# Late attention: each stage of value sums issued in two visits, its denominators between two units of maxima

## The chip, the cores and the metric

The kernel runs on one core of a Trainium2 chip. The metric is the device time of one execution in microseconds (us); the figure for a kernel is the median of its runs.

## The reference, cut to what matters

The reference is a two-layer decoder on x of shape (4, 512, 128): ALiBi self-attention, cross-attention to 77 tokens, a mixture of experts, a second self-attention ("late" in the kernel), three rounds of slot attention with a GRU, and a quantised feed-forward layer. The change touches only the second self-attention, with 16 heads of 8 dimensions:

```python
Q = (content @ Wq).reshape(b, n, HEADS, HEAD_DIM)
K = (content @ Wk).reshape(b, n, HEADS, HEAD_DIM)
V = (content @ Wv).reshape(b, n, HEADS, HEAD_DIM)
scores = jnp.einsum('bqhd,bkhd->bhqk', Q, K) / math.sqrt(HEAD_DIM)
alpha = jax.nn.softmax(scores, axis=-1)
causal = jnp.tril(jnp.ones((n, n), dtype=bool))
alpha = jnp.where(causal, alpha, jnp.zeros((), dtype=alpha.dtype))
Y = jnp.einsum('bhqk,bkhd->bqhd', alpha, V).reshape(b, n, d)
```

The mask comes after the softmax. So the denominator of a query sums over all 512 keys, while the weighted values sum only over keys up to the query.

## The kernel before

Every engine has its own program, written out by hand, and the programs meet at semaphores. The program of TensorE (PE) sets the order of the work: an instruction that waits holds back everything behind it on its engine.

The late attention treats 16 groups, n = 32 to 47 (`LATE` = 32): 4 batch elements with 4 groups of 4 heads each. `step(n)` runs one group in four quarters j = 0 to 3. In each quarter PE works on several things at once:

- **Maxima** (`maxima`, L1591) of the group after this one: 16 units per group, 4 per quarter, one matmul of 32 rows (one head) by 512 columns for each. Its result goes to one of three PSUM banks, `ring_bank`. VectorE reduces it to the negated row maximum `Mneg` (L1151) and so frees the bank. The heads come in the order 2, 3, 0, 1.
- **Scores** (`scores`, L1623) of this group: 8 units of two heads, 2 per quarter, into `pair_bank`, which holds two units. ScalarE takes the exponential of each into `probs` (`exps`, L774) and frees it (`s_free`). POOL then cuts the diagonal block by the causal triangle into `diag` (L630).
- **Value sums** (`sum_values`, L1672): stage s adds key tile s (128 keys) to `sum_bank` once the exponentials of units 2s and 2s + 1 and their `diag` are there. Stage s is issued in the quarter after its scores: s = 3 of the group before in quarter 0, then s = 0, 1, 2. It has three parts, each a matmul for each of the four heads, in float32, with 128 rows and 9 columns of weights. `only_sum` adds the denominators for queries 0 to 128(s + 1), `Vzero` the values for the diagonal block out of `diag`, and `Vone` both for the later queries (none in stage 3). Each stage has 640 columns in all. Stage 0 starts with `start=True` and so overwrites the bank: it waits until ScalarE has copied the previous group's sums out (`take_sums`, L782, semaphore `sums_taken`). The stage's last matmul raises `pv_done`.
- **Ring work** in the same three banks: selection of Q (`select_q`) and K (`select_k`) for a later group, taken by ScalarE (L750, L757), the turn of the maxima (`turn_maxima`, L1606), which VectorE adds into `Qf` (L1160), the turn of the sums (`turn_sums`, L1681), which VectorE divides into `O`, and, in the first eight groups, the next batch element's projections (`bring`): tokens and queries in the group with i = 0, keys with i = 1, values with i = 2.

The order of bank uses is fixed ahead (`ring_order`, `bank_table`), and a use waits until its bank is free (`take_bank`). In a late quarter PE's order is: maxima unit 0, first scores unit, maxima units 1 and 2, second scores unit, K selection (j = 0) or turn of the maxima (j = 3), the value sums' stage, maxima unit 3, turn of the sums (j = 1), projections, and at the group's end the Q selection for three groups on. ScalarE's order in quarter 0 is: Q copy, two exponentials, K copy, copy of the sums.

Of the kernel before, what the change touches and what calls it, by code (L numbers as in the profile page):

```python
# [68 lines left out]
def group_of(n):  # L69

    return KINDS[n // GROUPS], n // NG % B, n % NG
# [22 lines left out]
def units_before(n):  # L94
    ph = KINDS[min(n // GROUPS, 2)]
    return UNITS_AT[ph] + (n - KINDS.index(ph) * GROUPS) * EXP_UNITS[ph]
# [132 lines left out]
def stages_of(kind, j):  # L229

    a = sum(EXP_CHUNK[kind][:j])
    z = a + EXP_CHUNK[kind][j]
    return range(a // 2, z // 2)
# [80 lines left out]
def decoder(nc, w_split, w_down, w_slots, w_quant, vecs, rows, x_in, ctx_in, pen_in, penT_in,  # L314
            k16, k32, kj, out):
    with ExitStack() as ctx:
        def sb(name, shape, dt=F32):
            return ctx.enter_context(nc.sbuf_tensor(name, shape, dt))

        def sem(name):  # L320
            return ctx.enter_context(nc.semaphore(name))
# [56 lines left out]
        half = sb("half", [P, B * T])  # L378
# [61 lines left out]
        sm = {n: sem(n) for n in names}  # L440
# [995 lines left out]
        def _(pe):  # L1436
# [197 lines left out]
            def sum_parts(ph, s):  # L1634

                parts = []
                for k, q0, c in key_stages(ph)[s]:
                    if ph != "late":  # L1640
                        parts.append(("one", k, q0, S, c))
                        continue
                    lo, hi = k * P, (k + 1) * P
                    parts += [("sum", k, 0, hi, 0), ("zero", k, lo, hi, 0)]
                    if hi < S:
                        parts.append(("one", k, hi, S, hi))
                return parts

            def sum_values(n, s):


                ph, b, i = group_of(n)
                units = EXP_UNITS[ph]
                parts = sum_parts(ph, s)
                if s == 0:

                    pe.wait_ge(sm["sums_taken"], 1 + n)
                    pe.wait_ge(sm["v_staged"], n + 1 if ph != "late" else 2 * (n + 1) - LATE)

                pe.wait_ge(sm["s_free"], CREDIT + units_before(n) + 2 * s + 2)  # L1660
                if ph == "late":
                    pe.wait_ge(sm["diag_ready"], (n - LATE) * units + 2 * s + 2)
                m = C if ph == "cross" else P
                for e, (weights, k, q0, q1, c) in enumerate(parts):
                    for g in range(GH):
                        w = {"one": Vone[0:m, i % 2, k, g, :], "zero": Vzero[0:m, i % 2, k, g, :],
                             "sum": only_sum[0:m]}[weights]
                        c0 = (g % 2) * S + c
                        pr = probs[0:m, (i * units + 2 * s + g // 2) % PROB_SLOTS[ph], c0:c0 + q1 - q0]
                        if weights == "zero":  # L1670
                            pr = diag[:, 2 * s + g // 2, g % 2, :]
                        mm = nc.tensor.matmul(sum_bank[32 * g:32 * g + DH + 1, q0:q1], w, pr,  # L1672
                                              start=(s == 0 and e == 0), stop=True, skip_group_check=True)
                mm.then_inc(sm["pv_done"], 1)

            def turn_sums(n):

# [33 lines left out]
            def step(n):  # L1711


                end = chain_end(n)
                first = n in (0, LATE)
                if group_of(n)[0] == "cross":
                    short_step(n)
                    return
                for j in range(4):


                    m, mj = (n + 1, j + 1) if j < 3 else (n + 2, 0)
                    side_by_side = group_of(n)[0] == "late"
                    if m < end:
                        maxima(m, mj, last=1)
                    scores(n, j, last=1)
                    if m < end:
                        maxima(m, mj, first=1, last=2)
                    if side_by_side and m < end:
                        maxima(m, mj, first=2, last=3)  # L1730
                    scores(n, j, first=1)
                    if j == 0 and n + 2 < end:
                        select_k(n + 2)
                    if j == 3 and n + 1 < end:
                        turn_maxima(n + 1)
                    if m < end and not side_by_side:
                        maxima(m, mj, first=2, last=3)

                    of = n if j else n - 1
                    done = [] if first and j == 0 else stages_of(group_of(of)[0], (j - 1) % 4)  # L1740
                    for s in done:
                        sum_values(of, s)
                    if m < end:
                        maxima(m, mj, first=3)
                    if j == 1 and not first:
                        turn_sums(n - 1)
                    for use in batch_work(n, j):
                        bring(use)
                if n + 3 < end:
                    select_q(n + 3)  # L1750
# [294 lines left out]
```

## Time and profile before

| | us |
|---|---|
| median of 3 runs | 937.64 |
| lowest and highest run | 934.11, 937.92 |
| profiled execution, its own time | 935.62 |
| its span | 933.5 |
| PE, DVE, ACT, POOL busy | 795.5, 668.4, 547.7, 339.3 |

The span runs from the first instruction to the last; the profiled execution's own time is 2.1 us more. PE is TensorE's matmuls, DVE is VectorE, ACT is ScalarE, POOL is GpSimd. A matmul's record runs from its start to its modelled end and is longer than the time until the next can start, so PE's busy time counts neighbours twice where they overlap. Matmuls on different rows of the array can carry the same start time.

### The profile page before, as it was taken

The page shows a single profiled execution, that of the slowest core. Times are in us where ns is not written, and L with a number is a line of the kernel's source. Part 1 is how long each engine was busy: PE and PEld are TensorE (multiplying, and loading weights), DVE is VectorE, ACT ScalarE, POOL GpSimd, SP SyncE. Part 2 cuts the span into 40 slices and gives each one's busy share as a digit, 9 for nine tenths or more (in the row PEclk, how much of TensorE's full clock was granted, in tenths as well). Part 3 has the DMA queues.
Part 4 walks back from the last instruction along what each step waited for, and adds up shares of the span by engine and source line. Part 5 has one row for each costly group of instructions (what it writes and reads, how often), then busy time and mean ns, then how long its engine had stood idle before and what let it go on. Part 6 is the DMA issues. An engine that isn't in the chain of part 4 may idle for free.

```text
span 933.5 us, 17734 instructions
## 1 busy us (share of the span) xinstructions
PE 795.5 (85%) x7042; PEld 405.9 (43%) x7045; DVE 668.4 (72%) x1513; ACT 547.7 (59%) x797; POOL 339.3 (36%) x422
## 2 busy tenths in 40 slices
PE   2799999998998888899999688878888869999555
PEld 0355555555555545556565323323333323343224
DVE  4877777776555647888888858888888824545697
ACT  3265655565666655544555166767768667668454
POOL 2434344432244554200000024445554640531654
PEclk9999999999999989999999759999999997999857
DMA  9100000001000000000000000000000000000001
GB/s 258 69 2 1 1 1 2 1 1 52 1 2 1 2 1 2 1 1 1 1 1 1 1 1 2 1 1 2 2 2 2 2 1 1 0 1 0 0 1 46
DMA packets 3905, 10.97 MB, mean 12 GB/s; under 512 B 1110, under 2 KB 1622, under 8 KB 3491
## 3 DMA queue, kind: packets, MB, share of 16 engines
q1 hardware_dynamic: 3824, 9.83, 3.3%
q8 instruction: 57, 0.93, 0.4%
q14 instruction: 24, 0.20, 0.1%
HBM read 8.78 MB, written 1.05 MB: 11 GB/s over the span
## 4 chain that ended last, share of the span: by engine, by line
PE 57%; DVE 22%; ACT 10%; issue 5%; POOL 4%; DMA 1%; SPq 0%; POOLq 0%; DVEq 0%; ACTq 0%
PE sum_bank L1672 14%; PE pair_bank L1446 9%; DVE Mneg L1151 9%; PE ring_bank L1446 8%; PE ring_bank L1591 8%; PE sum_bank L1446 5%; PE pair_bank L1623 3%; ACT probs L774 3%; POOL ex L569 2%; DVE stats L1005 2%; PE ring_bank L1681 2%; ACT O L725 2%; PE ring_bank L1606 1%; POOL probs L638 1%; PE pair_bank L1850 1%
## 5 line engine op out<-in xcount | busy, mean ns | idle before, releaser
L1151 DVE TENSOR_REDUCE Mneg<-ring_bank 128x1 f16<-128x512 f32 (+3 forms) x576 | 304.9, 573 | 69.5 <-PE ring_bank L1591 35.8
L774 ACT ACTIVATE probs<-pair_bank 128x1024 f32<-128x1024 f32 (+2 forms) x256 | 240.8, 970 | 84.9 <-PE pair_bank L1627 33.3
L630 POOL TENSOR_TENSOR diag<-probs,seen 128x256 f32<-128x256 f32 x128 | 93.5, 731 | 113.1 <-ACT probs L774 112.7
L584 POOL TENSOR_TENSOR probs<-Kf,c 128x2048 f16<-128x2048 f16 (+1 forms) x32 | 68.9, 2153 | 168.3 <-DVE Kf L1141 108.8
L1591 PE MATMUL ring_bank<-probs,Qr 128*128 128x77 f16 (+4 forms) x512 | 95.6, 253 | 15.0 <-DVE Mneg L1151 9.2
L1591 PE MATMUL ring_bank<-Kf,Qr 32*128 32x512 f16 x256 | 80.2, 407 | 32.4 <-DVE Mneg L1151 22.7
L1672 PE MATMUL sum_bank<-probs,Vone 128*9 128x128 f32 (+4 forms) x1024 | 92.7, 446 | 2.9 <-ACT probs L774 2.2
L538 POOL TENSOR_TENSOR rstd<-rstd,half 128x4 f32<-128x4 f32 x24 | 24.4, 1017 | 183.1 <-DVE rstd L1025 182.8
L832 ACT ACTIVATE probs<-pair_bank 128x512 f32<-128x512 f32 x72 | 42.6, 594 | 59.1 <-PE pair_bank L1446 59.1
L1623 PE MATMUL pair_bank<-Qf,probs 128*128 128x512 f16 (+4 forms) x320 | 74.0, 319 | 0.5 <-ACT probs L774 0.5
L1591 PEld LDWEIGHTS ring_bank<-probs,Qr 128*128 128x128 f16 x512 | 45.5, 98 | 56.2 <-issue 21.1
L1446 PE MATMUL sum_bank<-stage,probs 128*128 128x128 f16 x864 | 56.1, 223 | 9.4 <-DVE x L1252 8.3
L1591 PEld LDWEIGHTS ring_bank<-Kf,Qr 32*128 32x128 f16 x256 | 19.6, 91 | 99.4 <-DVE Mneg L1151 45.9
L1273 DVE TENSOR_TENSOR probs<-probs,pair_bank 128x512 f32<-128x512 f32 x72 | 48.5, 683 | 18.3 <-ACT probs L832 18.0
L1446 PEld LDWEIGHTS sum_bank<-stage,probs 128*128 128x128 f16 x864 | 51.8, 100 | 21.2 <-issue 17.7
L1623 PE MATMUL pair_bank<-Qf,Kf 32*128 32x512 f16 x256 | 57.1, 397 | 0.7 <-ACT probs L774 0.7
L1446 PE MATMUL pair_bank<-Qh,wh 128*128 128x512 f16 x144 | 54.6, 379 | 1.8 <-DVE probs L1273 1.8
L1446 PE MATMUL pair_bank<-Qh,wl 128*128 128x512 f16 x144 | 54.6, 379 | 0.0
L1446 PE MATMUL pair_bank<-Ql,wh 128*128 128x512 f16 x144 | 54.6, 379 | 0.0
L750 ACT ACTIVATE Qr<-ring_bank,zero_vec 128x512 f16<-128x512 f32 x32 | 21.9, 685 | 51.3 <-PE ring_bank L1446 51.3
L725 ACT ACTIVATE O<-x,shift,rstd 128x128 f32<-128x128 f32 x96 | 39.3, 487 | 19.6 <-POOL shift L540 17.7
L1672 PE MATMUL sum_bank<-probs,only_sum 128*9 128x512 f32 (+3 forms) x512 | 47.8, 446 | 3.2 <-POOL diag L630 2.0
(274 smaller groups left out, 1653.8 us busy)
## 6 DMA issues: line engine op xcount, KB each, us to landing
stage<-w_split_dram SPq DMA_DIRECT2D x1, 2304.0 KB, 16.2
w<-w_down_dram SPq DMA_DIRECT2D x1, 1152.0 KB, 5.2
x<-x_in_dram SPq DMA_DIRECT2D x4, 256.0 KB, 4.1
out_dram<-x SPq DMA_DIRECT2D x4, 256.0 KB, 2.1
c<-k_dram SPq DMA_DIRECT2D x1, 641.0 KB, 5.6
diag<-pen_in_dram SPq DMA_DIRECT2D x1, 616.0 KB
w<-penT_in_dram SPq DMA_DIRECT2D x1, 616.0 KB
we<-w_slots_dram SPq DMA_DIRECT2D x1, 576.0 KB, 18.1
```

The costliest lines, as they stand in the source:

```text
L538: nc.gpsimd.tensor_tensor(rstd[:, r], rstd[:, r], half[:, r], ALU.pow).then_inc(sm["rstd_done"], 1)
L584: nc.gpsimd.tensor_tensor(alone[:, n % NG, :, 0:kw], Kf[:, n % NG, 0:kw].unsqueeze(1).to_broadcast([P, GH, kw]), c16[:, K_HEAD:K_HEAD + GH ...
L630: nc.gpsimd.tensor_tensor(diag[:, u], probs[:, u].rearrange("p (r c) -> p r c", r=2)[:, :, k * P:(k + 1) * P], seen[:].unsqueeze(1).to_bro ...
L725: nc.scalar.activation(xn[:, b, t, :], x[:, b, t, :], ACT.Identity, scale=rstd[:, n:n + 1], bias=shift[:, n:n + 1]).then_inc(sm["xn_ready" ...
L774: nc.scalar.activation(probs[:parts, (i * units + u) % slots].rearrange("p (a b) -> p a b", a=2)[:, :, 0:width], pair[:, :, 0:width], ACT. ...
L832: nc.scalar.activation(silu[:, n % 2, :], pair_bank[:, use % 2, 0], ACT.Silu).then_inc(sm["silu_done"], 1)
L1151: last_part = nc.vector.tensor_reduce(Mneg[:, i % 2, t:t + tiles, 32 * g + M_ROW], bank[:, c:c + tiles * w].rearrange("p (t k) -> p t k", ...
L1273: nc.vector.tensor_tensor(hid[:, e % 3, h, :], silu[:, n % 2, :], pair_bank[:, use % 2, 1], ALU.mult).then_inc(sm["s_free"], 1)
L1446: last = nc.tensor.matmul(dst, lhsT, rhs, start=(n == 0), stop=(n == len(pairs) - 1))
L1591: end = nc.tensor.matmul(dst, Qr[rows_of(n, g), i, t * P:(t + 1) * P], keys_of(n, g)[:, 0:w], start=True, stop=(ph != "cross"))
L1623: end = nc.tensor.matmul(dst[:, c:c + S - q0], keys_of(n, g)[:, k * P:k * P + m], Qf[rows_of(n, g), i, q0:S], start=True, stop=(ph != "cro ...
L1672: mm = nc.tensor.matmul(sum_bank[32 * g:32 * g + DH + 1, q0:q1], w, pr, start=(s == 0 and e == 0), stop=True, skip_group_check=True)
```

## The change

`sum_values` gets an argument `half`. With 0 it issues only the first part of the stage (the `only_sum` matmuls), with 1 the other parts, with None all as before. In the late groups `step` calls it with 0 between maxima unit 1 and unit 2, and with 1 where the whole stage stood. The waits are divided too: `sums_taken` and `v_staged` (stage 0) go with the first part, `diag_ready` and the raising of `pv_done` with the second. The last group's stage 3, issued behind the last `step`, stays whole, as do the attentions of the other kinds.

```diff
-            def sum_values(n, s):
+            def sum_values(n, s, half=None):
...
-                parts = sum_parts(ph, s)
-                if s == 0:
+                parts = list(enumerate(sum_parts(ph, s)))
+                if half is not None:
+
+                    parts = parts[1:] if half else parts[:1]
+                if s == 0 and not half:
 
                     pe.wait_ge(sm["sums_taken"], 1 + n)
                     pe.wait_ge(sm["v_staged"], n + 1 if ph != "late" else 2 * (n + 1) - LATE)
 
                 pe.wait_ge(sm["s_free"], CREDIT + units_before(n) + 2 * s + 2)
-                if ph == "late":
+                if ph == "late" and half != 0:
                     pe.wait_ge(sm["diag_ready"], (n - LATE) * units + 2 * s + 2)
                 m = C if ph == "cross" else P
-                for e, (weights, k, q0, q1, c) in enumerate(parts):
+                for e, (weights, k, q0, q1, c) in parts:
...
-                mm.then_inc(sm["pv_done"], 1)
+                if half != 0:
+                    mm.then_inc(sm["pv_done"], 1)
...
                     if m < end:
                         maxima(m, mj, first=1, last=2)
+                    of = n if j else n - 1
+                    done = [] if first and j == 0 else stages_of(group_of(of)[0], (j - 1) % 4)
+                    split = side_by_side and group_of(of)[0] == "late"
+                    if split:
+                        for s in done:
+                            sum_values(of, s, 0)
                     if side_by_side and m < end:
                         maxima(m, mj, first=2, last=3)
                     scores(n, j, first=1)
...
-                    of = n if j else n - 1
-                    done = [] if first and j == 0 else stages_of(group_of(of)[0], (j - 1) % 4)
                     for s in done:
-                        sum_values(of, s)
+                        sum_values(of, s, 1 if split else None)
```

What this makes of PE's order, in a late group without projections. `ring_bank<-Kf,Qr` is a unit of maxima, `pair_bank<-Qf,Kf` a unit of scores (two heads). First the end of quarter 0 and most of quarter 1, before:

```order
L1591 MATMUL ring_bank<-Kf,Qr 128x512 x2
L1623 MATMUL pair_bank<-Qf,Kf 128x512 x2
L1446 MATMUL ring_bank<-Kh,c 128x512
L1446 MATMUL ring_bank<-Kl,c 128x512
L1672 MATMUL sum_bank<-probs,only_sum 9x512 x4
L1672 MATMUL sum_bank<-diag,Vzero 9x128 x4
L1591 MATMUL ring_bank<-Kf,Qr 128x512 x2
L1623 MATMUL pair_bank<-Qf,Kf 128x512 x2
L1591 MATMUL ring_bank<-Kf,Qr 128x512 x2
L1623 MATMUL pair_bank<-Qf,Kf 128x512 x2
L1672 MATMUL sum_bank<-probs,only_sum 9x128 x4
L1672 MATMUL sum_bank<-diag,Vzero 9x128 x4
```

The same place with the change:

```order
L1591 MATMUL ring_bank<-Kf,Qr 128x512
L1675 MATMUL sum_bank<-probs,only_sum 9x512 x4
L1591 MATMUL ring_bank<-Kf,Qr 128x512
L1623 MATMUL pair_bank<-Qf,Kf 128x512 x2
L1446 MATMUL ring_bank<-Kh,c 128x512
L1446 MATMUL ring_bank<-Kl,c 128x512
L1675 MATMUL sum_bank<-diag,Vzero 9x128 x4
L1591 MATMUL ring_bank<-Kf,Qr 128x512 x2
L1623 MATMUL pair_bank<-Qf,Kf 128x512 x2
L1591 MATMUL ring_bank<-Kf,Qr 128x512
L1675 MATMUL sum_bank<-probs,only_sum 9x128 x4
L1591 MATMUL ring_bank<-Kf,Qr 128x512
```

The 512-column denominators of stage 3 and the 128-column ones of stage 0 now stand ahead of maxima unit 2 and the second scores; the rest of each stage stands where it was.

Second place, quarter 3, up to the Q selection, before:

```order
L1591 MATMUL ring_bank<-Kf,Qr 128x512 x2
L1623 MATMUL pair_bank<-Qf,Kf 128x512 x2
L1606 MATMUL ring_bank<-c,Mneg 128x128 x4
L1672 MATMUL sum_bank<-probs,only_sum 9x384 x4
L1672 MATMUL sum_bank<-diag,Vzero 9x128 x4
L1672 MATMUL sum_bank<-probs,Vone 9x128 x4
L1591 MATMUL ring_bank<-Kf,Qr 128x512
L1446 MATMUL ring_bank<-Qh,c 128x512
L1446 MATMUL ring_bank<-Ql,c 128x512
```

The same place with the change:

```order
L1591 MATMUL ring_bank<-Kf,Qr 128x512
L1675 MATMUL sum_bank<-probs,only_sum 9x384 x4
L1591 MATMUL ring_bank<-Kf,Qr 128x512
L1623 MATMUL pair_bank<-Qf,Kf 128x512 x2
L1606 MATMUL ring_bank<-c,Mneg 128x128 x4
L1675 MATMUL sum_bank<-diag,Vzero 9x128 x4
L1675 MATMUL sum_bank<-probs,Vone 9x128 x4
L1591 MATMUL ring_bank<-Kf,Qr 128x512
L1446 MATMUL ring_bank<-Qh,c 128x512
L1446 MATMUL ring_bank<-Ql,c 128x512
```

The 384-column denominators of stage 2 have moved ahead of maxima unit 2, the second scores and the turn of the maxima (L1606). The other engines' orders and the DMAs are as before.

## Rows read from the trace of the kernel before

**Rows 1.** Page, section 2: TensorE's granted clock in 40 slices of 23.3 us

```profile
PEclk9999999999999989999999759999999997999857
```

**Rows 2.** Groups by line, 560 to 750 us: busy us, mean ns, idle before, releaser

```profile
L1151 DVE TENSOR_REDUCE Mneg<-ring_bank 128x1 f16<-128x512 f32 x220 | 140.7, 686 | 28.4 <-PE ring_bank L1591 28.2
```

**Rows 3.** One plain late group: us, then busy PE, PEld, DVE, ACT, POOL

```profile
588.88:601.89 13.01, 11.51 (x133) 4.24 (x132) 10.89 (x21) 9.42 (x12) 6.33 (x10) 1.00 0.00 1
```

**Rows 4.** Timeline of PE, same group: start, us, engine, line, operation, count, idle before

```profile
588.34 0.39 PE L1446 MATMUL ring_bank<-Kh,c 128*128 128x512 f16 x1
588.57 0.38 PE L1446 MATMUL ring_bank<-Kl,c 128*128 128x512 f16 x1
588.88 1.05 PE L1672 MATMUL sum_bank<-probs,only_sum 128*9 128x512 f32 x8
589.74 0.40 PE L1672 MATMUL sum_bank<-diag,Vzero 128*9 128x128 f32 x8
590.08 0.39 PE L1591 MATMUL ring_bank<-Kf,Qr 32*128 32x512 f16 x2
...
591.25 0.39 PE L1591 MATMUL ring_bank<-Kf,Qr 32*128 32x512 f16 x1 [0.44 <-DVE Mneg L1151]
...
591.57 0.41 PE L1672 MATMUL sum_bank<-probs,only_sum 128*9 128x128 f32 x8
591.79 0.40 PE L1672 MATMUL sum_bank<-diag,Vzero 128*9 128x128 f32 x8
...
592.77 0.38 PE L1591 MATMUL ring_bank<-Kf,Qr 32*128 32x512 f16 x1
...
593.94 0.87 PE L1591 MATMUL ring_bank<-Kf,Qr 32*128 32x512 f16 x2
...
596.22 0.38 PE L1591 MATMUL ring_bank<-Kf,Qr 32*128 32x512 f16 x1
597.13 0.38 PE L1591 MATMUL ring_bank<-Kf,Qr 32*128 32x512 f16 x1 [0.52 <-DVE Mneg L1151]
...
597.81 0.38 PE L1606 MATMUL ring_bank<-c,Mneg 128*128 128x128 f16 x4 [0.29 <-DVE Mneg L1151]
598.13 0.83 PE L1672 MATMUL sum_bank<-probs,only_sum 128*9 128x384 f32 x8
598.78 0.40 PE L1672 MATMUL sum_bank<-diag,Vzero 128*9 128x128 f32 x8
...
599.65 0.39 PE L1446 MATMUL ring_bank<-Qh,c 128*128 128x512 f16 x1
...
600.18 0.39 PE L1591 MATMUL ring_bank<-Kf,Qr 32*128 32x512 f16 x1
...
600.50 0.92 PE L1591 MATMUL ring_bank<-Kf,Qr 32*128 32x512 f16 x2
...
604.26 0.39 PE L1591 MATMUL ring_bank<-Kf,Qr 32*128 32x512 f16 x1 [0.44 <-DVE Mneg L1151]
```

**Rows 5.** Timeline of ScalarE, the quarter Q0 of the next group

```profile
600.88 1.93 ACT L774 ACTIVATE probs<-pair_bank 128x1024 f32<-128x1024 f32 x2
602.68 0.70 ACT L757 ACTIVATE Kf<-ring_bank,qconst 128x512 f16<-128x512 f32 x1
603.25 0.62 ACT L782 ACTIVATE sums<-sum_bank 128x512 f32<-128x512 f32 x1
```

**Rows 6.** Timeline of VectorE, the same group

```profile
590.50 2.49 DVE L1151 TENSOR_REDUCE Mneg<-ring_bank 128x1 f16<-128x512 f32 x4 [1.02 <-PE ring_bank L1591]
...
598.23 0.42 DVE L1160 TENSOR_TENSOR Qf<-ring_bank,Qr 128x512 f16<-128x512 f16 x1
598.57 0.68 DVE L1151 TENSOR_REDUCE Mneg<-ring_bank 128x1 f16<-128x512 f32 x1
599.75 0.69 DVE L1151 TENSOR_REDUCE Mneg<-ring_bank 128x1 f16<-128x512 f32 x1 [0.49 <-PE ring_bank L1591]
```

**Rows 7.** Timeline of PE, a group with keys projected, U2 of Q2

```profile
567.56 0.39 PE L1591 MATMUL ring_bank<-Kf,Qr 32*128 32x512 f16 x1 [0.99 <-DVE Kl L1034]
```

## The prediction

> **What bounds the kernel now.** I read the page first, for the clock: TensorE runs at full speed for most of the span, at half in the slice around 550 us [rows 1]. The change touches one stage, the late attention from 540 to 764 us, so the rest is read there, with the groups by line, the busy time of one group and the timeline of its engines. From 560 to 750 us there are 28.4 us in which VectorE idled ahead of a maxima reduction, nearly all of it waiting for PE's maxima matmul [rows 2], and one late group without extra work takes 13.01 us, of which PE's records cover 11.51, VectorE's 10.89 and ScalarE's 9.42 [rows 3]. None is full. What sets the 13.01 is a loop between PE's order and the three ring banks, which the timeline of that group shows [rows 4].
>
> A group has four quarters, Q0 to Q3. I call a quarter's four maxima units U0 to U3, its two pairs of score matmuls S0 and S1, and the value sums of stage s visit s. Now PE runs U0, S0, U1, U2, S1, visit, U3. In Q1, U2 starts at 591.25 after PE had idled 0.44 us: the three banks are full, and it needs the bank that the previous quarter's U3 filled. Visit 0 follows at 591.57, and U3 only at 592.77, so VectorE has nothing new during the visit: at a visit 3 it idles 1.02 us, and 0.49 in Q3 [rows 6]. U2 waits for VectorE, VectorE waits for U3, and U3 stands behind the 1.20 us visit. U2 starts at 591.25, 594.43 (row 593.94, two matmuls, ends 594.81; less 0.38), 597.13, 601.03 (the same way from row 600.50) and 604.26.
>
> **The change part by part.** The order shows only PE's stream changed: 63 rows more, one for each visit that is split (3 in the first late group, 4 in each of 15). No matmul is added or removed; each split visit's denominator matmuls move ahead of U2 and S1. I call them the first part. Three things have prices.
>
> *Length of the first part.* 128 columns take 0.22 us (591.57 to 591.79), 384 take 0.65 (598.13 to 598.78), 512 take 0.86 (588.88 to 589.74) [rows 4]; 256 I put between, at 0.43. A group so moves 2.16 us forward and takes it out of what stands before U3.
>
> *Price of a split.* PE changes from 32-row matmuls to 128-row ones and back. Two 512-column matmuls follow each other at 0.23 us (588.34, 588.57), but a visit starts 0.32 after U2 and S1, which start together (591.25, 591.57): 0.09 us in, and I take 0.10. The last 128 columns of visit 3 need 0.34 until U3 (589.74, 590.08) against 0.22: 0.12 out. A split costs 0.22 us of PE time, 63 of them 13.9 us. What covers it is the wait of U2 for its bank. TensorEngine Tiling of the Trainium skill (Key Properties) speaks against the change: a switch of the tiling mode drains TensorE. By a whole drain the next matmul would wait out U2's 0.39 us instead of 0.32, each way in would cost 0.17, and the 63 some 4 us more. The rows above show the smaller sum, and I go by them.
>
> *Waits.* The first part needs the exponentials of its stage, but not POOL's diag, which only the second part waits for. The first part of stage 0 also needs ScalarE's copy of the previous group's sums, because it overwrites the bank. Until now U2 and S1 of Q1 stood ahead of that wait; now they stand behind it, and VectorE and ScalarE behind them.
>
> I now carry one plain group through, from 591.25, with durations and waits from rows 4 to 6.
> - Q1 to Q2: visit 0 has lost 0.22, so U3 comes at 592.55. VectorE reduces it 0.22 earlier and U1, which waits for that bank, moves from 593.94 to about 593.75. The first part (0.43) runs from 594.07 and U2 starts 594.62, against 594.43: 0.19 late.
> - Q2 to Q3: U3 at 594.62 + 0.32 + 0.65 + 0.12 = 595.71. U1 waits for the reduction of U2: 596.04 instead of 596.22. First part 0.65 + 0.12 from 596.36: U2 at 597.13, unchanged.
> - Q3 to Q0: the turn of the maxima waits for VectorE's reduction of U0, some 0.26 earlier than before: 597.55 for 597.81. The rest of visit 2 is 256 columns, so U3 starts 597.87 + 0.43 + 0.12 = 598.42 instead of 598.13 + 1.20 = 599.33. The Q selection then waits for the bank of Q3's U2. VectorE reduces that behind Qf, which followed the turn by 0.42, and took 0.34 until U2's reduction of 0.68 [rows 6]: 597.55 + 0.42 + 0.34 + 0.68 = 598.99, and the selection starts about 599.08 instead of 599.65. That 0.57 is the largest gain. U0 follows 0.53 behind the selection as before, U1 now 0.20 behind U0, since the reduction of Q3's U3, which it waited for until 600.44, ends about 599.7: U1 at 599.81 for 600.50. But the first part is the longest, 0.86 + 0.12 from 600.13: U2 at 601.11 against 601.03, 0.08 late.
> - Q0 to Q1: visit 3 has 128 columns left and U3 comes 0.78 early, but this does not help, because ScalarE is now the last: S1 at 601.11, 0.44 to its exponential, 0.91 for that, 0.57 for the K copy and 0.61 for the sums [rows 5] end at 603.64; first part at 603.70, + 0.34, U2 at 604.04 against 604.26.
>
> A plain group takes 12.79 us instead of 13.01: **0.22 gained** from waits of several tenths, because the new wait is only just shorter than the old. Eight groups are plain: 1.8 us.
>
> Where a batch's projections stand in the ring, PE idles longer ahead of U2 and covers the first part and its switches altogether: 0.99 us in the first of the two keys groups [rows 7]. By the same steps Q1 to Q2 gains 0.22 there instead of losing 0.19, which later waits cut to a total of 0.48 for the group: 1.0 for two. The two values groups idle less there and I give them 0.4 each: 0.8. The group with tokens and queries gains in Q1 in the same way, but in Q0 the queries' halves already keep PE late and the longest first part comes on top: 0.2. The first late group starts at the 1.2 GHz clock (PEclk 5 in its slice [rows 1]), where each length doubles and PE has little idle: 0.3. At the end no maxima are left and S1 must arrive within one exponential (0.91); behind the first part it takes 0.39 + 0.22 + 0.22 to 0.86 us, which is late by 0 to 0.56 in the four stages, in sum 1.04, a part of it covered by ScalarE's other work: minus 0.4.
>
> Sum: 1.8 + 1.0 + 0.8 + 0.2 + 0.3 - 0.4 = 3.7 us. The profiled execution took 935.62, so 931.9; that execution lies 2.0 below the median of the three runs (937.64), against which the **forecast is 933.9 us**.
>
> The cost of a first part with its wait can't be read from any row. From above, if every split stood on the path: 13.9 us lost. From below, if VectorE never waited again: its 2.1 us idle in the plain group (13.01 - 10.89) times 15 groups, 32 us gained. I take the carried group, since each step of it starts from a row of the same group.
>
> **Rivals.**
> *VectorE becomes the bound.* If the smoother order removes half of the 2.1 us idle per group, 15 groups gain 16 us: 922. For it: the chain of Q1 to Q3 has PE and VectorE within 0.2 of each other. Against: in the carried group the sums wait and the longest first part take back what the second parts give. A smaller form, 0.6 per group, gives 928.6.
> *A wash.* The gain of Q3 needs the Q selection early; if VectorE's order (Qf, then U2) holds it by another 0.2, a plain group gains nothing and the projection groups give 1 to 2: 936.1.
> *The sums wait decides (slower).* Mechanism: S1 of Q0 now stands behind the 0.98 us first part; its exponential, the K copy and the sums follow on ScalarE, and U2 of Q1 stands behind all of them. It turns the sign once S1 of Q0 is over 0.30 us later than before (0.08 + 0.22). Should the 0.57 gained at the Q selection not come, S1 is 0.65 late, and each group ends 0.35 later: 15 x 0.35 = 5 us, 942.9.
> *Full price (slower).* The drains fall on PE's path in every quarter: 63 x 0.22 = 13.9 us, 951.5. This is the case for the Trainium skill's drain rule, TensorEngine Tiling (Key Properties), on a PE that has no slack. Against it: the idles of 0.44 to 0.99 ahead of U2 [rows 4, 7].
>
> **How the numbers follow.** Forecast 0.48; VectorE bound, full or smaller form, 0.12; wash 0.22; sums wait 0.12; full price 0.06. 0.5% of the time, 4.7 us, is about what a measurement of this kernel can tell from no change; faster means under 932.95, slower over 942.3. The forecast lies 1 us above the first line, and the runs before spread over 3.8 us, so of its 0.48 I count 0.24 as faster; with 0.12, and 0.03 of the wash, faster is 0.39. Half of the sums wait and the full price make slower 0.12. The rest, 0.49, is within. Range 927 to 941: it leaves out the full price, half of the sums wait and the VectorE bound's larger form, together under 0.2.
>
> **What would show it.** In the profile after, a plain late group (from one 512-column denominator part to the next) takes 12.8 us; the wait of U2 ahead of S1 is mostly gone; PE waits for ScalarE's sums ahead of the first part of stage 0, a wait that the trace of before lacks; and the Q selection starts right behind VectorE's reduction of U2, ahead of U3's. A group over 13.0 with PE waiting for sums is the slower rival; a group at 13.9 without PE idle is the full price; a group below 12.4 is VectorE's bound. The stages before 540 us and after 764 us must keep their lengths; if these move, my account is wrong.

## The result, and the profile after

The changed kernel takes 929.26 us, the median of 9 runs (927.11 to 932.07). The kernel before took 937.64 us beside it (9 runs). The ratio is 0.9915, 95% interval 0.9900 to 0.9931: 8.4 us faster, where 3.7 were forecast. The profiled execution took 928.72 us with a span of 926.6.

The clock first, as before [rows 1]. The page of the changed kernel, section 2:

```profile
PEclk9999999999999989999999969999999999999857
```

The slice in which the late stage starts, 5 before, is now 6. The slice ahead of it (7, now 9) and the one from 770 us (7, now 9) lie outside the late stage, in code that the change does not touch. The groups by line of the same stretch as [rows 2], 560 to 750 us (busy us, mean ns, idle before and its releasers), first PE's maxima before the change, then the two groups after it:

```profile
L1591 PE MATMUL ring_bank<-Kf,Qr 32*128 32x512 f16 x217 | 65.9, 385 | 20.6 <-DVE Mneg L1151 13.5 <-DVE Kl L1034 2.0 <-ACT Qr L750 1.0
...
L1151 DVE TENSOR_REDUCE Mneg<-ring_bank 128x1 f16<-128x512 f32 x218 | 138.9, 686 | 22.7 <-PE ring_bank L1591 22.1
L1591 PE MATMUL ring_bank<-Kf,Qr 32*128 32x512 f16 x218 | 67.6, 385 | 6.8 <-ACT Kf L757 4.2 <-ACT Qr L750 1.0 <-DVE Kl L1034 0.9
```

VectorE's idle time ahead of the reductions fell from 28.4 to 22.7 us. PE's idle time ahead of its maxima fell from 20.6 to 6.8 us, and the main releaser there is now not VectorE but ScalarE's K copy. One plain late group (us, then busy PE, PEld, DVE, ACT, POOL), cut at the last maxima unit of its quarter 0, which answers to [rows 3]:

```profile
656.67:669.30 12.63, 11.90 (x136) 3.81 (x132) 10.90 (x19) 9.65 (x12) 7.55 (x11) 1.00 0.00 1
```

The group takes 12.63 us instead of 13.01, with the same VectorE work. The timeline of PE around it, from the start of quarter 0 on; it answers to [rows 4] (start, us, engine, line, operation, count, idle before):

```profile
654.18 0.39 PE L1591 MATMUL ring_bank<-Kf,Qr 32*128 32x512 f16 x1
654.50 1.05 PE L1675 MATMUL sum_bank<-probs,only_sum 128*9 128x512 f32 x8
655.48 0.39 PE L1591 MATMUL ring_bank<-Kf,Qr 32*128 32x512 f16 x1
...
657.60 0.39 PE L1591 MATMUL ring_bank<-Kf,Qr 32*128 32x512 f16 x1 [0.32 <-ACT Kf L757]
658.08 0.41 PE L1675 MATMUL sum_bank<-probs,only_sum 128*9 128x128 f32 x8
658.42 0.38 PE L1591 MATMUL ring_bank<-Kf,Qr 32*128 32x512 f16 x1
...
661.77 0.39 PE L1591 MATMUL ring_bank<-Kf,Qr 32*128 32x512 f16 x1
...
663.50 0.83 PE L1675 MATMUL sum_bank<-probs,only_sum 128*9 128x384 f32 x8
664.26 0.38 PE L1591 MATMUL ring_bank<-Kf,Qr 32*128 32x512 f16 x1
...
666.22 0.39 PE L1446 MATMUL ring_bank<-Qh,c 128*128 128x512 f16 x1 [0.25 <-DVE Mneg L1151]
666.45 0.38 PE L1446 MATMUL ring_bank<-Ql,c 128*128 128x512 f16 x1
666.76 0.38 PE L1591 MATMUL ring_bank<-Kf,Qr 32*128 32x512 f16 x1
...
666.82 0.39 PE L1591 MATMUL ring_bank<-Kf,Qr 32*128 32x512 f16 x1
667.13 1.05 PE L1675 MATMUL sum_bank<-probs,only_sum 128*9 128x512 f32 x8
668.11 0.39 PE L1591 MATMUL ring_bank<-Kf,Qr 32*128 32x512 f16 x1
```

U2 has lost its waits for VectorE, and each first part ends where U2 starts. In Q1, PE waits 0.32 us at U1 for ScalarE's K copy, and then for the copy of the sums. The next view is ScalarE's timeline of the same stretch [rows 5]:

```profile
656.86 0.68 ACT L757 ACTIVATE Kf<-ring_bank,qconst 128x512 f16<-128x512 f32 x1
657.43 0.60 ACT L782 ACTIVATE sums<-sum_bank 128x512 f32<-128x512 f32 x1
```

The sums end at 657.43 + 0.60 = 658.03 and the first part of stage 0 starts at 658.08, 0.48 us behind U1, where 0.32 would do. This is the new wait; since U1's matmul covers most of it, the profile puts no idle time on it. VectorE's timeline shows what is left of its idle time [rows 6]:

```profile
654.55 2.05 DVE L1151 TENSOR_REDUCE Mneg<-ring_bank 128x1 f16<-128x512 f32 x3 [0.42 <-PE ring_bank L1591]
657.10 2.49 DVE L1151 TENSOR_REDUCE Mneg<-ring_bank 128x1 f16<-128x512 f32 x4 [0.51 <-PE ring_bank L1591]
660.15 0.69 DVE L1151 TENSOR_REDUCE Mneg<-ring_bank 128x1 f16<-128x512 f32 x1 [0.56 <-PE ring_bank L1591]
...
663.28 1.89 DVE L1151 TENSOR_REDUCE Mneg<-ring_bank 128x1 f16<-128x512 f32 x3 [0.16 <-PE ring_bank L1591]
...
665.48 1.28 DVE L1151 TENSOR_REDUCE Mneg<-ring_bank 128x1 f16<-128x512 f32 x2
```

The 1.02 us at visit 3 have become pieces of about half a microsecond.

**Where the 8.4 us are.** From the first scores of the late stage to the last turn of the sums, the profile before has 537.55 to 763.33 us, 225.8; the one after 540.32 to 757.74, 217.4, which is 8.4 less. As whole executions the two profiles differ by less, 6.9 us (935.62 and 928.72), because the code ahead of the stage took 2.8 us longer in the second and the code behind it 1.3 less. That the stage alone gives the difference of the medians to a tenth is in part chance. Here a step n runs from its first scores (`pair_bank<-Qf,Kf` on PE's timeline) to those of the next; no matmul moves over this cut (us):

| steps | before | after | gained | forecast |
|---|---|---|---|---|
| 32, the first late group | 20.90 | 17.16 | 3.74 | 0.3 |
| 33 and 37, keys | 14.87, 15.64 | 14.81, 15.45 | 0.26 | 1.0 |
| 34 and 38, values | 13.86, 13.86 | 13.23, 13.24 | 1.24 | 0.8 |
| 36, tokens and queries | 14.83 | 14.40 | 0.43 | 0.2 |
| 41, tokens for the slots | 14.27 | 13.95 | 0.32 | none |
| 42, the one behind it | 13.22 | 13.42 | -0.20 | 0.2 |
| 35, 40, 44, plain | 13.01 | 12.63 | 1.1 | 0.7 |
| 39, 43, plain, ScalarE has more | 13.42 | 12.88 | 1.1 | 0.4 |
| 45 to the last turn | 38.45 | 38.09 | 0.36 | 0.0 |

They add up to 8.4 measured and 3.6 forecast. The forecast's terms were worked out for groups cut a little later in quarter 0, so neighbouring rows are best read together.

### The profile page after: what moved, and what is told of

Its sections match the earlier page's. It is cut to its first block, busy times and chain, and to the rows that moved or that the text cites. A ratio compares the mean times of both kernels' runs of the same rounds, so it can differ in the third digit from the quotient of the medians.

```text
span 926.6 us, 17734 instructions
## 1 busy us (share of the span) xinstructions
PE 803.9 (87%) x7042; PEld 400.0 (43%) x7045; DVE 668.2 (72%) x1513; ACT 549.5 (59%) x797; POOL 338.6 (37%) x422
## 4 chain that ended last, share of the span: by engine, by line
PE 57%; DVE 22%; ACT 12%; issue 4%; POOL 3%; DMA 1%; SPq 0%; POOLq 0%; DVEq 0%; ACTq 0%
PE sum_bank L1675 12%; PE pair_bank L1446 9%; DVE Mneg L1151 9%; PE ring_bank L1446 8%; PE ring_bank L1591 8%; PE sum_bank L1446 5%; PE pair_bank L1623 4%; ACT probs L774 3%; PE ring_bank L1685 2%; DVE stats L1005 2%; ACT O L725 2%; POOL ex L569 1%; ACT sums L782 1%; POOL probs L638 1%; PE pair_bank L1855 1%
## 5 line engine op out<-in xcount | busy, mean ns | idle before, releaser
L774 ACT ACTIVATE probs<-pair_bank 128x1024 f32<-128x1024 f32 (+2 forms) x256 | 243.5, 969 | 86.7 <-PE pair_bank L1627 33.4
L725 ACT ACTIVATE O<-x,shift,rstd 128x128 f32<-128x128 f32 x96 | 39.3, 485 | 20.6 <-POOL shift L540 17.8
L1595 PE MATMUL ring_bank<-c 128*128 128x128 f16 x256 | 50.1, 226 | 0.0
```

Source lines behind the costliest of these rows:

```text
L725: nc.scalar.activation(xn[:, b, t, :], x[:, b, t, :], ACT.Identity, scale=rstd[:, n:n + 1], bias=shift[:, n:n + 1]).then_inc(sm["xn_ready" ...
L774: nc.scalar.activation(probs[:parts, (i * units + u) % slots].rearrange("p (a b) -> p a b", a=2)[:, :, 0:width], pair[:, :, 0:width], ACT. ...
L1595: end = nc.tensor.matmul(dst[:, t * P:w], ident16, c16[:, K_MASK:K_MASK + w - t * P], start=False, stop=True, skip_group_check=True)
```

## The experiments

Each is the changed kernel with one edit. "The late stage" is the stretch named above, read in the profile of each; lengths of groups are cut as in the table, and a plain group is one like that of step 40.

**Only the first late group split.**

```diff
+                            if n == LATE:
+                                sum_values(of, s, 0)
...
-                        sum_values(of, s, 1 if split else None)
+                        sum_values(of, s, 1 if split and n == LATE else None)
```

> The split only in the first late group (n = 32), which begins at the 1.2 GHz clock; 3 visits split. Theory A (the split fills the waits there, so TensorE comes back to 2.4 GHz earlier): this group alone keeps its gain of some 4 us, the kernel takes about 934. Theory B (the clock rose earlier in that one profile by chance, the split itself is worth 0.3 there as predicted): 937.3, no difference to measure.

Measured: 935.23 us (12 runs), ratio 0.9984 (0.9966 to 1.0002). The interval reaches from 3 us faster to no change. In the profile the first group takes 17.16 us, 3.7 less than before, and steps 33 to 44 have the lengths of before within 0.02. TensorE's clock is what differs. The windows of the kernel before (us, busy PE, PEld, DVE, ACT, POOL, then granted clock, DMA share, GB/s):

```profile
545.00:550.00 5.00, 4.13 (x28) 1.46 (x28) 2.94 (x5) 2.42 (x3) 0.85 (x2) 0.50 0.01 3
550.00:555.00 5.00, 4.56 (x40) 1.20 (x35) 3.13 (x6) 3.77 (x7) 1.99 (x3) 0.50 0.00 0
555.00:560.00 5.00, 4.44 (x33) 1.38 (x25) 1.97 (x5) 1.88 (x3) 0.68 (x3) 0.71 0.00 0
```

and of this kernel:

```profile
545.00:550.00 5.00, 5.00 (x36) 1.50 (x33) 1.96 (x4) 2.19 (x3) 1.08 (x2) 0.54 0.00 0
550.00:555.00 5.00, 4.40 (x60) 1.63 (x57) 4.89 (x10) 4.76 (x8) 2.19 (x3) 1.00 0.01 3
```

A granted clock of 0.50 is 1.2 GHz, 1.00 is 2.4 GHz. In the kernel before, 0.71 of 555 to 560 us puts the step up at about 557.9 us, 20.4 us behind the first scores (537.55). Here 0.54 of 545 to 550 puts it at 549.6, 10.6 us behind them (539.03). Ahead of it PE was busy without a gap (5.00 of 5.00 us), where the kernel before had gaps (4.13). The largest in these windows is 0.87 us, from 10.1 to 10.95 us behind its first scores. First the row of the kernel before, then the same place here, where the first part of stage 1 stands in the gap, from 10.25 us behind the first scores on:

```profile
548.50 0.60 PE L1591 MATMUL ring_bank<-Kf,Qr 32*128 32x512 f16 x1 [0.87 <-DVE xTl L1034]
...
549.28 0.76 PE L1675 MATMUL sum_bank<-probs,only_sum 128*9 128x256 f32 x8
550.21 0.39 PE L1591 MATMUL ring_bank<-Kf,Qr 32*128 32x512 f16 x1 [0.18 <-DVE xTl L1034]
```

In the kernel before, too, the step came behind matmuls without an idle time between them, those from 552.69 us on. By the time alone this run does not reach 3.7 us: a dip of the clock at 730 to 740 us (0.89 and 0.77), which the profiles of before and of the change lack there, takes 1.5 back in this profile. Whether it belongs to this kernel or to this execution is open. Nor does the dip explain the median: the profiled execution (932.28 us) is the second fastest of the twelve (932.02 to 937.60), and the others have no profile.

**All but the first group split.**

```diff
+                            if n > LATE:
+                                sum_values(of, s, 0)
...
-                        sum_values(of, s, 1 if split else None)
+                        sum_values(of, s, 1 if split and n > LATE else None)
```

> The split in groups 33 to 47 only, 60 visits. Theory A: the gain of the first group is missing, so of the 8.4 measured some 4.5 stay: 933. Theory B: nearly all stays, since the steady groups carry it (0.37 to 0.69 each): 930.

Measured: 933.08 us (12 runs), ratio 0.9949 (0.9929 to 0.9969). From step 33 on the lengths are those of the change; the first group takes 20.94, as before (20.90). The clock:

```profile
555.00:560.00 5.00, 4.56 (x39) 1.30 (x36) 3.30 (x6) 3.92 (x8) 1.65 (x3) 0.50 0.01 3
560.00:565.00 5.00, 5.00 (x36) 1.56 (x34) 1.89 (x4) 1.22 (x2) 1.73 (x4) 0.57 0.00 0
```

It steps up at about 564.3 us, again 20.4 us behind the first scores (543.90). The late stage is 4.6 us shorter than before; with the first group's 3.7 that makes 8.3 of the 8.4. So two unlike gains stand in this change: some 3.7 us in the first group, where the step of the clock is the large difference to be seen, and 4.6 spread over the rest. Worked out in the same way, the step to full speed came 9.9 to 10.7 us behind the first scores in the eleven kernels here that split or move visits in the first group, and 20.4 us in the two that do not. Each kernel has one profiled execution, and that of this run (936.48 us) is the slowest of its twelve (928.06 to 936.48), so how often the step comes early or late is open. The mean granted clock of all runs points the same way: 0.949 before (60 runs) and 0.948 here, 0.952 in the change and in the run with only the first group split.

**Stage 0 whole.** This takes away the first part that waits for ScalarE's sums ahead of U2 and S1.

```diff
+                            if s != 0:
+                                sum_values(of, s, 0)
...
-                        sum_values(of, s, 1 if split else None)
+                        sum_values(of, s, 1 if split and s != 0 else None)
```

> Stage 0 stays whole behind S1, stages 1 to 3 are split. Theory sums wait (U2 of Q1 stands behind ScalarE's copy of the sums and this costs): without it U2 of Q1 starts some 0.5 us earlier and visit 0 is 0.2 longer, a plain group takes about 12.35 instead of 12.64, the kernel about 925. Rival (the wait is covered, VectorE or the ring hold the group): plain group 12.6 to 12.7, kernel 929 to 930.

Measured: 924.41 us (6 runs), ratio 0.9870 (0.9847 to 0.9893); a plain group takes 12.29 us. PE in Q1:

```profile
654.30 0.64 PE L1591 MATMUL ring_bank<-Kf,Qr 32*128 32x512 f16 x2 [0.32 <-ACT Kf L757]
654.56 0.39 PE L1623 MATMUL pair_bank<-Qf,Kf 32*128 32x512 f16 x2
654.88 0.41 PE L1675 MATMUL sum_bank<-probs,only_sum 128*9 128x128 f32 x8
```

U1 still waits 0.32 for the K copy, but U2 and S1 follow 0.26 behind it, where the change has 658.42 - 657.60 = 0.82. The first part of stage 0, with its wait for the sums, cost the change 0.35 us a plain group; the late stage is 3.4 us shorter without it (214.1 for 217.4). The wait by itself is 0.16 us of the 0.82 and the part's matmuls are 0.34; this run takes both away and does not price them apart. This is the mechanism of the prediction's third rival, the sums wait, at a price that the gains outweigh.

**Stage 3 whole.** This takes away the longest first part, which delays S1 of Q0.

```diff
+                            if s != 3:
...
+                        sum_values(of, s, 1 if split and s != 3 else None)
```

> Stage 3 stays whole, stages 0 to 2 are split. Theory longest part (the 512-column first part ahead of U2 in Q0 delays S1, its exponential, the K copy and the sums): S1 of Q0 comes 0.98 us earlier after the Q selection's wait, but visit 3 is 0.75 longer ahead of U3; the sums then come 0.4 earlier: plain group 12.4, kernel 926. Rival (the short rest of visit 3 is what keeps VectorE fed): plain group 12.9, kernel 933.

Measured: 924.87 us (6 runs), ratio 0.9872 (0.9850 to 0.9893); 12.42 us a plain group. PE in Q0 and Q1:

```profile
654.79 0.38 PE L1591 MATMUL ring_bank<-Kf,Qr 32*128 32x512 f16 x1 [0.40 <-ACT Qr L750]
654.79 0.39 PE L1623 MATMUL pair_bank<-Qf,Kf 32*128 32x512 f16 x2
...
657.20 0.39 PE L1591 MATMUL ring_bank<-Kf,Qr 32*128 32x512 f16 x1
657.68 0.41 PE L1675 MATMUL sum_bank<-probs,only_sum 128*9 128x128 f32 x8
```

U2 and S1 of Q0 now wait 0.40 us, for ScalarE's Q copy, instead of 0.98 for a first part, and U1 of Q1 finds the K copy done. In time, removing the delay of S1 in Q0 is worth as much as removing the first part in Q1 (924.87 and 924.41 us). In a plain group it is worth less, 0.21 us for 0.35, and in the steps right behind a group with tokens (33, 37 and 42) more, 0.58 to 0.79 us for about 0.36.

**Both whole; only stages 1 and 2 split.**

```diff
+                            if s in (1, 2):
...
+                        sum_values(of, s, 1 if split and s in (1, 2) else None)
```

> Stages 0 and 3 stay whole behind S1, only stages 1 and 2 are split (31 visits instead of 63, half of the drains). Each alone took a plain group from 12.63 to 12.29 (stage 0 whole) and 12.42 (stage 3 whole). Theory A (the two costs, the sums wait and the longest first part, are separate, and each drain saved counts 0.22): plain group 12.1 to 12.2, kernel 921. Theory B (both act through the same chain, S1 of Q0, K copy, sums, U2 of Q1, so the gains do not add; visit 3 whole ahead of U3 leaves VectorE idle again for 1 us): plain group 12.3 to 12.4, kernel 924 to 925.

Measured: 926.48 us (6 runs), ratio 0.9897 (0.9872 to 0.9921); 12.63 us a plain group, as long as with all four split. The gains do not add. PE in Q1:

```profile
656.38 0.38 PE L1591 MATMUL ring_bank<-Kf,Qr 32*128 32x512 f16 x1 [0.44 <-DVE Mneg L1151]
656.38 0.39 PE L1623 MATMUL pair_bank<-Qf,Kf 32*128 32x512 f16 x2
```

With visit 3 whole, U3 of Q0 is late again; with no first part ahead of U2 in Q1, nothing covers that, and the wait of 0.44 us for VectorE of the kernel before [rows 4] is back. It has half of the change's switches and the same plain group, but as it has the wait for VectorE back as well, it does not price the switches alone.

**The whole stage moved ahead of U2.**

```diff
-                            sum_values(of, s, 0)
+                            sum_values(of, s)
...
-                    for s in done:
-                        sum_values(of, s, 1 if split else None)
+                    for s in (() if split else done):
+                        sum_values(of, s)
```

> Each stage goes whole between U1 and U2, in one visit, with its wait for the diag blocks: the place is tested without the split. The theory of the filled wait needs the split: the whole 1.20 us ahead of U2 is longer than U2's wait of 0.44 to 0.52, so U2 and S1 come 0.7 us late and U3 only 0.3 early: plain group 12.9 to 13.2, kernel 935 to 940. Rival (only the place counts): like the change, 12.6 and 929.

Measured: 967.04 us (6 runs), ratio 1.0343 (1.0309 to 1.0377); 15.05 us a plain group. I had expected 935 to 940 us. PE in Q3 of a plain group:

```profile
681.53 0.38 PE L1591 MATMUL ring_bank<-Kf,Qr 32*128 32x512 f16 x1 [0.56 <-DVE Mneg L1151]
682.80 0.83 PE L1675 MATMUL sum_bank<-probs,only_sum 128*9 128x384 f32 x8 [0.88 <-ACT probs L774]
...
685.84 0.39 PE L1446 MATMUL ring_bank<-Qh,c 128*128 128x512 f16 x1 [0.80 <-DVE Mneg L1151]
```

U2 and S1 stand behind a visit that waits 0.88 us for the exponentials, which themselves come late because S1 of the quarter before stood behind its own visit. The earlier place alone loses time; the gain needs the division. This run moves the wait for `diag` forward too, which the run after the next tests by itself.

**Sums ahead of the K copy on ScalarE.** Another cure for the sums wait.

```diff
                     exps(n, j)
+                    late = group_of(n)[0] == "late"
+                    if late and j == 0 and n > LATE:
+                        take_sums(n - 1)
...
-                    if j == 0 and n not in (0, LATE):
+                    if j == 0 and n not in (0, LATE) and not late:
```

> The change, and on ScalarE in Q0 of a late group the copy of the sums ahead of the K copy. If PE's wait for the sums ahead of the first part of stage 0 is what sets Q0 to Q1, the sums come 0.57 us earlier; but U1 stands ahead of it and waits for the bank of the K copy, which comes 0.48 later. Theory: the K copy takes the place of the sums, U1 comes at 0.48 later, first part right behind it, U2 of Q1 about as before or 0.1 to 0.3 late: plain group 12.6 to 12.9, kernel 929 to 933. Rival (sums alone decide): plain group 12.3, kernel 924.5.

Measured: 932.20 us (10 runs), ratio 0.9949 (0.9931 to 0.9967); 12.95 us a plain group, 0.32 longer than the change. PE in Q1:

```profile
658.56 0.38 PE L1594 MATMUL ring_bank<-Kf,Qr 32*128 32x512 f16 x1 [0.81 <-ACT Kf L757]
658.87 0.41 PE L1678 MATMUL sum_bank<-probs,only_sum 128*9 128x128 f32 x8
```

The first part now follows U1 without a wait, but U1 itself waits 0.81 us for the K copy, where it waited 0.32. ScalarE makes the two copies one behind the other, and exchanging them moved the wait from the first part to U1.

**The wait for POOL's `diag` kept at the first part.**

```diff
-                if ph == "late" and half != 0:
+                if ph == "late":
```

> The change with the wait for POOL's diag blocks put back ahead of the first part (the order of the matmuls is the change's). In a plain group the diag blocks are long there, so 12.63 stays; in the last groups, where the exponentials pace the rest, each first part waits 0.8 us more and S1 behind it: 0 to 3 us slower than the change, 929 to 932.

Measured: 945.01 us (6 runs), ratio 1.0092 (1.0075 to 1.0109); 13.23 us a plain group: slower than before. PE in Q3:

```profile
669.55 0.83 PE L1675 MATMUL sum_bank<-probs,only_sum 128*9 128x384 f32 x8 [0.64 <-POOL diag L630]
```

I had expected POOL to be early enough, and it is 0.64 us late there. So the division of the waits is part of the gain: 0.6 us a group hangs on it, more than the 0.38 that the change gains.

**A mixture.** Stage 3 whole in the groups in which the run with stage 3 whole seemed the shorter, stage 0 whole in the others.

```diff
+                    whole = 3 if of - LATE in (0, 4, 6, 7, 9, 11) else 0
...
+                            if s != whole:
+                                sum_values(of, s, 0)
...
+                        sum_values(of, s, 1 if split and s != whole else None)
```

> Stage 3 whole in groups i = 0, 4, 6, 7, 9 and 11 of the late attention (counted from the first; those in which the run with stage 3 whole was the shorter), stage 0 whole in the others. Theory A, each group's length is set inside the group: first late group 17.42, tokens and queries 14.66, second values group 13.10, its neighbour 12.65, slots group 13.94, the 12.87 group 12.65, the others as with stage 0 whole; 2.1 us less than stage 0 whole alone (924.4), so 922.3. Theory B, the gain depends on the neighbours keeping the same pattern (VectorE and ScalarE arrive at a boundary in the state that the group before left): the groups that change pattern lose 0.1 to 0.4 each and the sum is 924 to 926.

Measured: 926.16 us (5 runs), ratio 0.9876 (0.9856 to 0.9897). The choice goes by the group that a stage belongs to, but visit 3 is issued in the next group's step. So a step behind a change of pattern has visits 3 and 0 both whole, or both split. With both whole the wait of before is back ahead of U2 in Q1, and such plain steps (40 and 44) take 12.64 us, as in the run with only stages 1 and 2 split (12.63), and not 12.28, as with stage 0 whole:

```profile
655.91 0.38 PE L1591 MATMUL ring_bank<-Kf,Qr 32*128 32x512 f16 x1 [0.44 <-DVE Mneg L1151]
```

**The mixture without splits at the end.** `split` also asks for `m < end`.

> As the mixed version, and from quarter 3 of group 46 on, where no maxima are left, no stage is split. Theory A (the prediction's term for the end): the first part ahead of the last score matmuls makes ScalarE's exponentials late, so whole stages gain 0.4. Theory B (profile of the change: ScalarE runs its last six exponentials without a gap): nothing hangs on the split here; from U2 of Q1 in group 46 to the last stage of sums stays at 18.9 to 19.1 us, and the time is the mixed version's within 0.3.

Measured: 929.47 us (6 runs, 922.11 to 930.61), ratio 0.9894 (0.9865 to 0.9924). From the first scores of step 45 to the last turn it takes 37.93 us, the mixture 37.96; the late stage has 215.05 us in both. In the mixture the splits at the end cost nothing and give nothing.

**The mixture by the step.** `n - LATE` for `of - LATE`, so that each step has exactly one of the two visits whole.

> The mixed version with the choice made by the step in which the visits are issued, not by the group that they belong to: in each step exactly one of visit 3 (of the group before) and visit 0 is whole. The profile of the mixed version shows both whole in the steps that follow a change of pattern (13.14 us instead of 12.29, PE waiting 0.44 for VectorE ahead of U2 in Q1) and both split in the others (12.38 and 14.37). Theory A, the pair within a step decides: plain steps 12.3 to 12.45, no 13.14 left, sum of the late stage 1.5 to 2.5 below stage 0 whole alone: 922 to 923. Theory B, a change of pattern costs for itself: steps after a change stay 0.3 or more above their length in the unmixed runs, and the time is 924 to 926.

Measured: 927.20 us (6 runs, 920.36 to 928.69), ratio 0.9871 (0.9842 to 0.9901). The wait for VectorE in Q1 is gone, and plain steps take 12.28 us with visit 0 whole and 12.65 (step 39) with visit 3 whole, as in the two unmixed runs. But the late stage takes 213.9 us, against 214.1 with stage 0 whole and 213.4 with stage 3 whole, where I had expected about two microseconds less than with stage 0 whole. In all three mixtures each of the 16 steps has, within 0.01 us, the length that it has in the unmixed kernel with the same visits whole in that step (in the second mixture the last two steps excepted). So the theory that the pair within a step decides was right, and its total was wrong because the choice of the six steps was.

That choice came from lengths cut at the K selection. A kernel that splits stage 3 has its first part, 0.98 us, ahead of that cut, and one that does not has all of visit 3 behind it, so lengths cut there can't be compared between them: this very run shows plain steps of 11.78 us by that cut. By the cut used here, stage 3 whole is the better in steps 33, 37 to 39, 42, 43, 46 and 47, stage 0 whole in the others. The sum of the shorter ones is 212.1 us, an estimate, 1.3 below stage 3 whole; that mixture was not run.

The best versions are those with one whole stage, 924.4 and 924.9 us, 1.3% below before; by their intervals they are also below the change (0.9893 at most against 0.9900 at least). Between these two and the mixtures nothing is settled.

## Why the prediction was right, and where it was not

**The loop that sets a group's length: right.** The waits of U2 for VectorE are gone, and the four steps from U2 to U2 came out as 3.35, 2.49, 3.85 and 2.95 us (658.42 to 661.77, 664.26, 668.11 and 671.06), against 3.37, 2.51, 3.98 and 2.93 worked out. The Q selection starts right behind VectorE's reduction of U2 (666.22, behind the first of the two reductions from 665.48), as said.

**The size of the plain group: 0.38 for 0.22.** The miss is in Q3 to Q0. I let U1 follow U0 by 0.20 us, since I had VectorE end its reduction of U3 at 0.62 behind the start of the Q selection. The two reductions ran without a gap and ended 0.54 behind it (665.48 + 1.28 = 666.76), so U1 followed U0 by 0.06 (666.76, 666.82). Groups 39 and 43, in which ScalarE has more to do, I counted as plain; they gained 0.54. The time of the rival in which VectorE becomes the bound in its smaller form, 928.6, lies nearer to the measured 929.26 than my forecast does, but that is chance: it asked for 0.6 a group, and VectorE still idles 1.73 us in a plain one (12.63 - 10.90).

**The price of a split: right where it could be read.** The 512-column first part holds PE from 654.50 to 655.48, 0.98 us, which is 0.86 and 0.12; it starts 0.31 to 0.32 behind U1. TensorEngine Tiling of the Trainium skill (Key Properties) has a switch of the mode drain TensorE. By a whole drain the first part would start 0.39 behind U1, the length of U1's record; the trace shows less. That every switch falls on the path (951.5 us) is refuted by the measured 929.26. What the switches still cost where nothing covers them no run shows apart.

**The sums wait: right as a mechanism.** Stage 0 whole is worth 0.35 us a group. So the first part of stage 0 and its wait take back about half of what the division would give (0.38 and 0.35), and not more, as the carried group had it.

**The first late group: the term that failed.** I gave it 0.3 us, since PE has little idle there, and took the 1.2 GHz clock as given for its length. Both were wrong. PE had gaps to fill, the largest in the windows shown 0.87 us. With the split visits came a stretch in which PE had no gap, and the clock was back after 10 us and not after 20. The group gained 3.7 us, in the change as in the run with only this group split. This one term is most of the difference between the 3.7 us forecast in all and the 8.4 measured. That the changed order in this group brings the early step is shown by the profiles, eleven against two, with one execution each; that it does so by closing the gaps is argued from these rows.

**The end: minus 0.4 was 0.** The mixture takes as long with and without splits there. S1 did come behind the first part, but ScalarE had a backlog of exponentials there and ran six without a pause (748.57 us, 6.25 long). Of the 0.36 us gained from step 45 on, 0.31 lie in step 45 itself.

**Projections: near in sum.** Keys and values gave 1.5 for 1.8, tokens and queries 0.43 for 0.2, but the keys by themselves 0.26 for 1.0. The steps that gained least are those right behind a group with tokens: 33, 37 and 42, with 0.06, 0.20 and -0.20. With stage 3 whole they gain 0.64, 0.78 and 0.60, so there the 0.98 us of the longest first part, ahead of S1 in quarter 0, cost the most.

**The other stages.** I wrote that they must keep their lengths. In the two profiles they did not, by the 2.8 and 1.3 us given above. I read this as no effect of the change: over the thirteen kernels, whose code ahead of it is the same, the late stage starts anywhere from 537.6 to 543.9 us, with dips of the clock at other places each time (a granted clock of 0.69 from 340 to 350 us before, 0.52 there and 0.85 from 370 to 380 in the change, 0.83 from 350 to 360 in the mixture). The same spread makes a single profile's total a poor measure of a few microseconds here.

## What to carry to other kernels

Two engines that wait for each other around a ring of banks lose time to the longest block that stands between two refills. Dividing that block can pay even where each division costs a switch, if the waits are divided with it. Before a part is moved forward, find its latest input, here ScalarE's copy of the sums: leaving that part whole was worth 3.4 us of the late stage here. The longest part, which delays what stands behind it, was as well left whole. Where an engine's clock is low at the start of a stage, cost its gaps apart, since closing them may bring the clock back sooner. And compare lengths of single groups only between cuts that the change moves nothing across: cut so, they could be picked apart and joined here to within 0.01 us, and cut elsewhere they misled the choice of a mixture.

## What the hardware showed that was not expected

The step of TensorE's clock from 1.2 to 2.4 GHz came 20.4 us behind the first scores in both kernels that leave the first late group undivided (557.9 - 537.55 and 564.3 - 543.90), 10.6 us behind them in the one that divides only this group, and 10.7 in the changed kernel. The windows of the latter:

```profile
545.00:550.00 5.00, 5.00 (x33) 1.57 (x33) 2.08 (x3) 1.87 (x2) 1.60 (x3) 0.50 0.00 0
550.00:555.00 5.00, 4.79 (x52) 1.42 (x51) 4.24 (x7) 4.63 (x8) 1.47 (x2) 0.90 0.01 3
```

0.90 of 550 to 555 us puts the step at 551.0, against first scores at 540.32. Reordering a few matmuls halved the time from the first scores to the step. The first group became 3.7 us shorter with it, where no other step of the stage gained more than 0.62.
